# Cross-attention on one core: weighted sums one chunk later as a single block with 32-column max matmuls, and new orders on three engines

### Which function is being tuned?

```python
# x: 32 x 56 x 128; ctx: 32 x 1500 x 128; 16 heads of 8 in the cross attention
def _L0_xattn_ref(queries, keys, values, Wq, bq, Wk, bk, Wv, bv, Wo, bo):
    q = relu(queries @ Wq + bq); k = relu(keys @ Wk + bk); v = relu(values @ Wv + bv)
    q, k, v = (_split_heads(q), _split_heads(k), _split_heads(v))
    scores = einsum('bhqd,bhkd->bhqk', q, k) / sqrt(dk)
    attn = softmax(scores, axis=-1)
    y = einsum('bhqk,bhkd->bhqd', attn, v)
    return relu(y_merged @ Wo + bo)
...
x = x + _L0_xattn_ref(_layernorm(x), ctx, ctx, ...)
x = x + _L0_ffn_ref(_layernorm(x), ...)      # a small attention and 8 experts, untouched by the change
```

### Which lines change?

The weighted sums of a chunk, until now spread over the step of their own chunk, are all taken in the next step (`before`), alternating with max matmuls 0 to 3. These four are each issued as four matmuls of 32 columns of the array, where `q_max` is laid out as four groups of 28 columns padded to 32 (the maxima then lie on 128 partitions). `probs` has eight buffers instead of three. `keys` moves to the head of TensorE's step and `relu_keys` to the head of ScalarE's, `y_back` goes from the last place of step `k % 3 == 0` to step `k % 3 == 1`, the statistics from `k % 3 == 1` to `k % 3 == 2`, and context loads start one chunk earlier.

```diff
@@ TensorE
+                keys_of = t.k_stack[0:ROWS, kk % PERIOD, pair, :]
+                if pair < 4:
+                    for c in range(4):
+                        m = pe.matmul(m_bank[pair % 2][32 * c:32 * c + 32, 0:CH], q_max[:, kk // CPB % 2, pair, c, :],
+                                      keys_of, start=True, stop=True)
+                    m.then_inc(maxs_done, 1)
+                else:
+                    pe.matmul(m_bank[pair % 2][:, 0:CH],
+                              q_max[:, kk // CPB % 2, pair, :, :].rearrange("p c q -> p (c q)"), keys_of,
+                              start=True, stop=True).then_inc(maxs_done, 1)
...
@@ keys
                 if k % 3 == 1:
+                    wait(pe, yn_ready, 2 * i + k // 3)
+                if k % 3 == 2:
                     wait(pe, o_ready, 2 * i + k // 3)
                 if k % 3 == 0:
                     wait(pe, shift_ready, 2 * (2 * i + k // 3 + 1))
...
@@ TensorE step
+                before = (i if k else i - 1, k - 1 if k else PERIOD - 1)
+                keys(i, k)
+                for tile in range(NT):
+                    pv(*before, tile)
+                    max_scores(i, k, tile)
                 scores(i, k, 0)
-                max_scores(i, k, 0)
-                pv(i if k else i - 1, k - 1 if k else PERIOD - 1, 3)
-                max_scores(i, k, 1)
+                max_scores(i, k, 4)
+                y_back(i, k)
                 scores(i, k, 1)
+                y_turn(i, k)
+                max_scores(i, k, 5)
+                values(i, k)
+                max_scores(i, k, 6)
                 out_proj(i, k)
-                max_scores(i, k, 2)
-                pv(i, k, 0)
-                max_scores(i, k, 3)
-                keys(i, k)
-                max_scores(i, k, 4)
-                values(i, k)
-                max_scores(i, k, 5)
                 scores(i, k, 2)
-                y_turn(i, k)
-                max_scores(i, k, 6)
-                pv(i, k, 1)
+                max_scores(i, k, 7)
                 max_rows(i, k)
                 scores(i, k, 3)
-                max_scores(i, k, 7)
-                pv(i, k, 2)
-                y_back(i, k)
...
@@ ScalarE step
+                relu_keys(i, k)
+                exp(i, k, 0, 0)
+                exp(i, k, 0, 1)
+                exp(i, k, 1, 0)
+                exp(i, k, 1, 1)
+                turn_back(i, k)
+                exp(i, k, 2, 0)
+                exp(i, k, 2, 1)
+                shift_rows(i, k)
                 exp(i, k, 3, 0)
                 exp(i, k, 3, 1)
...
@@ VectorE step
             def step(i, k):
                 parts_of_max(i, k)
                 pair_max(i, k, 0)
+                statistics_a(i, k)
+                pair_max(i, k, 1)
+                statistics_b(i, k)
+                pair_max(i, k, 2)
+                statistics_c(i, k)
+                pair_max(i, k, 3)
                 finish_a(i, k)
-                pair_max(i, k, 1)
+                pair_max(i, k, 4)
+                pair_max(i, k, 5)
+                values(i, k)
+                pair_max(i, k, 6)
+                finish_b(i, k)
                 finish_c(i, k)
-                pair_max(i, k, 2)
-                statistics_a(i, k)
-                pair_max(i, k, 3)
-                statistics_b(i, k)
-                pair_max(i, k, 4)
-                statistics_c(i, k)
-                values(i, k)
-                pair_max(i, k, 5)
-                finish_b(i, k)
-                pair_max(i, k, 6)
                 pair_max(i, k, 7)
```

More of the change, by code:

```diff
@@ L45 @@
 EPS_LN, EPS_RMS = 1e-5, 1e-6
+NPR = 8
 GROUPS = [(0, 3, 0, 0, 0), (3, 3, 1, 0, 25), (6, 3, 2, 0, 50), (9, 3, 3, 0, 75),
@@ L109, in cross_attention @@
         kp = sb("kp", [D, 3, 3, CH], BF16)
[L110 to L115, removed]
+        probs = sb("probs", [128, NPR, H * SQ])
+        q_max = sb("q_max", [ROWS, 2, HP, 4, 32], BF16)
+        max_part = sb("max_part", [128, 2, HP, CPB])
+        neg_max = sb("neg_max", [128, HP])
+        max_res = sb("max_res", [128, HP])
+        max_cut = sb("max_cut", [128, HP, 3], BF16)
         y_raw = sb("y_raw", [128, YW])
@@ L206, in at, with steps @@
             return i * PERIOD + k
-        def steps(eng, step):
+        def steps(eng, step, unrolled=1):
             for k in range(1, PERIOD):
@@ L216, in steps @@
                 step(0, k)
-            with eng.Fori(1, NCH // PERIOD - 1) as i:
+            with eng.Fori(1, NCH // PERIOD - unrolled) as i:
                 for k in range(PERIOD):
                     step(i, k)
-            for k in range(PERIOD):
-                step(NCH // PERIOD - 1, k)
+            for i in range(NCH // PERIOD - unrolled, NCH // PERIOD):
+                for k in range(PERIOD):
+                    step(i, k)
         block = ctx.enter_context(nc.Block())
@@ L245, in step @@
                         stack_q(j // 2, j % 2, slice(B_FIRST, B), q_rest_stacked)
-                load_ctx(i, k + 6)
+                load_ctx(i, k + 7)
                 n = at(i, k + 5)
@@ L252, in step @@
                 if there(n):
+                    cut = n + 1 if k else (i + 1) * PERIOD
                     wait(sp, scores_done, 2 * NT * (n - 5))
-                    sp.wait_ge(kcut_ready, n + 1)
+                    sp.wait_ge(kcut_ready, cut)
                     for s in range(NSLOT):
@@ L293, in _ @@
             step(-1, 0)
-            steps(sp, step)
+            steps(sp, step, unrolled=2)
             for dst, src in ((t.g1[:, :], ins["g1"]), (t.g2[:, :], ins["g2"]), (t.ff_wq[:, :], ins["fWq"]),
@@ L311, in _ @@
             g.wait_ge(ident, 1)
+            g.memset(q_max[:, :, :, :, :], 0.0).then_inc(pool, 1)
             g.memset(t.q_stack[:, :, :, 0:B_FIRST, :].rearrange("p g h b q -> p (g h) (b q)").bitcast(U32), 0)\
@@ L322, in _ @@
             g.memset(t.q_turn[SHIFT:128, :, :], 0.0).then_inc(pool, 1)
-            g.wait_ge(pool, 2)
+            g.wait_ge(pool, 3)
             def step(i, k):
@@ L346, in step @@
                         g.wait_ge(q_stacked if b == 0 else q_rest_stacked, 16 * 2 * NSLOT)
-                    g.tensor_copy(grid(q_max[:, kb % 2, :]), q_rows(b)).then_inc(qmax_ready, 1)
+                    g.tensor_copy(q_max[:, kb % 2, :, :, 0:28].rearrange("p g c q -> p (g c) q"), quarters(b))\
+                        .then_inc(qmax_ready, 1)
                 b, kb = 2 * i + k // 3 + 1, k // 3 + 1
@@ L353, in grid, with quarters @@
                 return a.rearrange("p (g q) -> p g q", q=SQ)
+            def quarters(b):
+                a = t.q_stack[:, :, :, :, :].rearrange("p g h b (u q) -> p (g h) b u q", u=2)
+                if isinstance(b, int):
+                    return a[:, :, b, :, :]
+                return a[:, :, bass.ds(b, 1), :, :].rearrange("p g o u q -> p g (o u) q")
             def q_rows(b):
@@ L371, in exp @@
                     if half == 0:
-                        wait(a, pv_done, NT * n + tile - 2)
-                    a.activation(probs[0:TK, (NT * k + tile) % 3, HALF * half:HALF * (half + 1)],
+                        wait(a, pv_done, NT * n + tile - (NPR - 1))
+                    a.activation(probs[0:TK, (NT * k + tile) % NPR, HALF * half:HALF * (half + 1)],
                                  s_bank[j % 3][0:TK, 0:HALF], ACT.Exp, scale=SCALE).then_inc(probs_ready, 1)
@@ L381, in turn_back, with relu_keys @@
                     a.copy(ynT[:, :], bank_b[:, 0:SQ]).then_inc(ynT_ready, 1)
-            def step(i, k):
+            def relu_keys(i, k):
                 n = at(i, k + 6)
[L385 to L389, removed]
                 if there(n):
@@ L398, in step, with shift_rows @@
                         .then_inc(k1_ready, 1)
-                exp(i, k, 2, 0)
-                exp(i, k, 2, 1)
+            def shift_rows(i, k):
                 b = 2 * i + (k + 1) // 3
@@ L406, in step @@
                                bank[SHIFT:SHIFT + 3, 0:HALF]).then_inc(shift_ready, 1)
+            def step(i, k):
+                relu_keys(i, k)
[7 more added lines that the diff above has]
+                shift_rows(i, k)
                 exp(i, k, 3, 0)
@@ L443, in pair_max @@
                     v.tensor_reduce(max_part[:, kk // CPB % 2, pair, kk % CPB:kk % CPB + 1],
-                                    m_bank[pair % 2][0:PQ, 0:CH], AX_X, ALU.max).then_inc(max_read, 1)
+                                    m_bank[pair % 2][:, 0:CH], AX_X, ALU.max).then_inc(max_read, 1)
             def finish_a(i, k):
@@ L497, in statistics_a @@
                 b = 2 * i + k // 3 - 1
-                if k % 3 == 1 and there(b, B):
-                    r = slice(64, 64 + SQ) if k == 1 else slice(0, SQ)
+                if k % 3 == 2 and there(b, B):
+                    r = slice(64, 64 + SQ) if k == 2 else slice(0, SQ)
                     v.bn_stats(x_stats[r, :], x_new[r, :]).then_inc(stats_ready, 1)
@@ L511, in statistics_c @@
                 b = 2 * i + k // 3 - 1
-                if k % 3 == 1 and there(b, B):
```

(26 more changed lines are left out.)

### What does the profiler show before the change?

One profiled execution on the slowest core, in us unless ns is written; L12 is line 12 of the kernel. 1 busy time (PEld: TensorE's weight loads), 2 busy tenths in 40 slices (PEclk: granted clock), 3 DMA queues, 4 the chain that ended last, 5 costly groups with the idle time before them and its releaser, 6 DMA issues. The chain is left out here.

```text
span 1139.0 us, 31858 instructions
## 1 busy us (share of the span) xinstructions
PE 1013.4 (89%) x11130; PEld 689.9 (61%) x11130; DVE 863.6 (76%) x2029; ACT 591.0 (52%) x1169; POOL 409.8 (36%) x378
## 2 busy tenths in 40 slices
PE   1523899999999999999999999999999999488998
PEld 0311566666666666666666666666666666276665
DVE  7613677777777787778787877777877873888998
ACT  1200565666666656666665656666656566254221
POOL 6311444444444444444444444444444430201000
PEclk9755899999999999999999999999999999798999
DMA  3688787888788888888887788887888870000001
GB/s 79 73 100 102 114 117 114 117 116 114 108 120 113 116 113 113 114 117 114 115 116 108 113 117 114 115 116 109 118 113 116 113 103 5 21 2 1 22 21 32
DMA packets 109582, 107.23 MB, mean 94 GB/s; under 512 B 14281, under 2 KB 108617, under 8 KB 109545
## 3 DMA queue, kind: packets, MB, share of 16 engines
q1 hardware_dynamic: 109544, 106.74, 66.9%
HBM read 28.01 MB, written 0.92 MB: 25 GB/s over the span
## 5 line engine op out<-in xcount | busy, mean ns | idle before, releaser
L443 DVE TENSOR_REDUCE max_part<-m_bank 112x1 f32<-112x500 f32 x768 | 506.8, 674 | 188.3 <-PE m_bank L683 179.1
L373 ACT ACTIVATE probs<-s_bank 125x448 f32<-125x448 f32 x768 | 375.5, 541 | 191.5 <-PE s_bank L666 189.3
L683 PE MATMUL m_bank<-k_stack,q_max 96*112 96x500 bf16 x768 | 307.8, 404 | 39.5 <-DMA k_stack<-kp 21.1
L337 POOL TENSOR_TENSOR kp<-k,kp 128x500 bf16<-128x500 f32 x96 | 109.2, 1137 | 520.5 <-ACT kp L397 440.5
L699 PE MATMUL y_sum<-probs,v_aug 125*25 125x168 f32 (+1 forms) x4608 | 255.3, 296 | 0.2 <-ACT probs L373 0.2
L666 PEld LDWEIGHTS s_bank<-q_turn,k_stack 128*125 128x125 bf16 x3072 | 225.4, 138 | 44.0 <-issue 20.4
L666 PE MATMUL s_bank<-q_turn,k_stack 128*125 128x112 bf16 x3072 | 246.4, 223 | 1.1 <-ACT q_turn L405 0.6
L699 PEld LDWEIGHTS y_sum<-probs,v_aug 125*25 125x25 f32 (+1 forms) x4608 | 136.2, 100 | 104.9 <-issue 65.5
L683 PEld LDWEIGHTS m_bank<-k_stack,q_max 96*112 96x112 bf16 x768 | 100.4, 131 | 125.5 <-issue 57.5
L393 ACT ACTIVATE k<-bank_b,bk 128x500 f32<-128x500 f32 x96 | 65.1, 678 | 204.7 <-PE bank_b L715 204.7
L715 PE MATMUL bank_b<-cT,wk 128*128 128x500 f32 x192 | 101.2, 609 | 28.7 <-DMA cT<-in_ctx 28.7
(11 more groups left out here) (173 smaller groups left out, 809.1 us busy)
## 6 DMA issues: line engine op xcount, KB each, us to landing
k_stack<-kp SPq DMA_DIRECT2D x576, 125.0 KB, 4.6
cT<-in_ctx SPq DMA_DIRECT2D x96, 250.0 KB, 5.0
q_stack<-qp SPq DMA_DIRECT2D x12, 210.0 KB
w<-in_W SPq DMA_DIRECT2D x27, 64.0 KB, 2.0
k_stack<-k_stack SPq DMA_DIRECT2D x5, 250.0 KB, 22.9
out<-x SPq DMA_DIRECT2D x8, 112.0 KB
x<-in_x SPq DMA_DIRECT2D x2, 336.0 KB
x<-in_x SPq DMA_DIRECT2D x2, 112.0 KB
```

The source lines that it names most:

```text
L337: g.tensor_tensor(kp[:, k % 3, 1, :], k32[:, k % 2, :], kp[:, k % 3, 0, :], ALU.subtract)
L373: a.activation(probs[0:TK, (NT * k + tile) % 3, HALF * half:HALF * (half + 1)], s_bank[j % 3][0:TK, 0:HALF], ACT.Exp, scale=SCALE).then_in ...
L443: v.tensor_reduce(max_part[:, kk // CPB % 2, pair, kk % CPB:kk % CPB + 1], m_bank[pair % 2][0:PQ, 0:CH], AX_X, ALU.max).then_inc(max_read, 1)
L683: pe.matmul(m_bank[pair % 2][0:PQ, 0:CH], q_max[:, kk // CPB % 2, PQ * pair:PQ * (pair + 1)], t.k_stack[0:ROWS, kk % PERIOD, pair, :], sta ...
```

### What were the times without the change?

| what | value |
|---|---|
| median of 3 runs | 1141.08 us (1139.65 to 1141.21) |
| span of the profiled execution | 1139.0 us |
| TensorE matmul busy | 89% of the span, 99% or so of the slices with chunks |
| VectorE / ScalarE / GpSimd busy | 76% / 52% / 36% |
| max reduction, L443 (VectorE) | 768 times, mean 674 ns |
| exponential of half a tile, L373 (ScalarE) | 768 times, mean 541 ns |
| copy of half of the maxima rows, L405 (ScalarE) | mean 520 and 525 ns, two a batch |
| output of a batch, L486 to L491 (VectorE) | from 511.14 to 512.13 us |
| three statistics of a batch with three reductions between, L443 to L516 (VectorE) | from 512.13 to 515.86 us |
| the cuts of the maxima, L561 to L567 (VectorE) | from 518.52 to 519.26 us |
| all 24 max reductions and what lies between, one batch | 26.7 us (the same place of two batches: TensorE at 474.16 and at 500.88 us) |

### Faster or slower?

Slower: a run takes 2.7% more time than it did.

The changed kernel takes 1172.06 us (median of 4 runs, 1169.19 to 1173.72) against 1141.05 us before: 2.7% slower, ratio 1.0271 with a 95% interval of 1.0256 to 1.0287. The forecast was 1145 us. It held slower for a little likelier than faster (0.46 against 0.42), and the time lies at the very top of its range (1172).

The account below looks back on a forecast made before the run. TensorE was taken to bound the chunk stage, at 26.7 us a batch; -2.5 + 0.8 + 0.9 + 1.3 - 0.4 = +0.1 us a batch, some 3 us over 32 batches, plus 1 us for the last sums: 1145 us, range 1105 to 1172.

Parts of the forecast that it names:

- a sum of +0.1 us a batch: Chunk stage: -2.5 + 0.8 + 0.9 + 1.3 - 0.4 = +0.1 us a batch, some 3 us over 32 batches.
- The block was to save 2.5: TensorE's sums and max matmuls: 0.69 us a pair instead of 0.95, plus 0.2 entering and leaving; 2.5 us less a batch.
- The keys' wait for the normalised batch: Second chunk: keys wait for VectorE's normalisation, which starts after the copy of the values and a reduction; 0.8 us.
- The keys' wait for the copies of the maxima rows: First chunk: keys wait for both copies, behind two exponentials, against 1.5 us of TensorE work; 0.9 us.
- VectorE behind the block: Output, cuts of the maxima and statistics follow closely among reductions, with only two max banks; VectorE falls behind: 1.3 us.
- old waits that go: Waits that were there before the change and go with it: some 0.4 us a batch less.
- The forecast's way to the other side: VectorE and ScalarE keep up better than placed, half of the new waits vanish: 1098 us; chance of faster 0.42.

### Why the forecast held in direction and missed the size

The main cause: the block of sums and 32-column max matmuls saves TensorE time, and the new orders put TensorE into waits that give back more. Keys at the head of the step want a PSUM bank that the end of a batch and the maxima rows still hold, and score products follow each other so closely that they wait for ScalarE. With three changes of order (normalisation ahead of the copy of the values, statistics one chunk later, the half of the maxima rows in the keys' bank first), and the block kept, the kernel took 1111.9 us: 60 us less than the change as made, 29 us less than the kernel before. With full-width max matmuls in the same block it took 1168.6 us, so that the 32-column form is worth 57 us.

The forecast of slower came true, but the forecast hardly chose (0.46 against 0.42, with a sum of +0.1 us a batch between them), and errors of 0.8 to 1.0 us a batch in several of its terms partly cancelled. In that the direction was luck.

Term by term, in us a batch of three chunks (the chunk stage has 32 batches):

- The block was to save 2.5. A sum and a max matmul were taken as 0.95 us before and 0.69 us after. Before, the pair costs 0.90 on average (0.60 out of the sum, but 0.31 into it, not 0.35). After, 12 pairs with their exits take 8.65 unstalled, and entering the block from the keys costs 0.15 each time. So 10.8 went to 9.1: 1.7 saved. The mechanism was right, the term 0.8 too large, most of it because one row of 0.35 us, whose max matmul stood behind another product than most, was taken for all twelve. The Trainium skill, in TensorEngine Tiling (Array Packing), section Key Properties, says that changing the tiling mode drains the engine and that different tiles operate independently. The trace agrees with both as far as it goes: entering costs 0.09 us more from a max matmul (0.31 against 0.215) and 0.15 us more from the keys, and products of different tiles overlap.
- The keys' wait for the normalised batch was put at 0.8. Normalising before the copy of the values took away 0.96 of it, and 27 us of the time. Right.
- The keys' wait for the copies of the maxima rows was put at 0.9; the trace shows 0.58 (1.04 from scores to keys against 0.46). Right in kind. The figure does not follow from the durations that the forecast gave for it: two exponentials and two copies, 2.12, less 1.5 of TensorE work, is 0.62, which is near the trace. The rows themselves were missed: before, they ran in column tiles beside a sum and cost 0.22; now they stand alone and wait for the copy of the values, 0.79. With the keys' half first the kernel took 1157.6 us, 14.5 less.
- VectorE behind the block was put at 1.3 of new waits, against 0.4 of old waits that go. Moving the statistics took away 0.73 and 19 us. Nearly all of it lies in one batch of two, where a copy of mean and variance lasts 1.01 us and a max matmul then waits 0.83 us. But waits for late reductions, behind a copy of 0.88 us and a cut of the maxima of 0.79 us, came to 0.7 before the change too. So of the 0.9 that the forecast added on balance next to nothing came: the change moved this wait and hardly added to it.
- Not foreseen: score products wait for ScalarE. The second half of one reuses a bank whose exponential isn't done, now that only one max matmul lies between two score products; 0.46 us becomes 0.70 in four places of a batch and 0.59 in a fifth, 1.1 in all with what hides behind the waits above, against 0.1 before. That this wait is ScalarE's is shown for the last scores of a chunk alone, where a second max matmul in between brought 0.70 down to 0.49; for the others it is inferred from the same distance and from the waits of the weight loads, 9.2 us after against 1.8 before in the same 500 us.

So the step that failed is the sum. It set 2.5 us saved against 3.0 of new waits, and counted only 0.4 of old waits that go. Measured, 1.7 are saved and 1.3 of the old go (1.09 at the scores and 0.17 at the sums), but what stands after the change comes to 4.0: 2.03 ahead of the keys, 1.32 at other scores, 0.23 in the block, 0.31 at the rows, 0.09 at the output product. (In the last two, 0.09 each seems to be no wait: the distance from the max matmul is 0.306 instead of 0.215 even where nothing is seen to hold it.) With 0.3 more for rows that no longer run beside a sum and 0.2 less in other groups, that is +1.1 us a batch where +0.1 was forecast, 34 us against 3; 31 us were measured. The largest terms that it lacked are the 1.0 of ScalarE and the 0.6 of the rows.

The forecast's way to the other side was that half of the new waits vanish, 1098 us; it lay outside the forecast's own range. That it was no fancy is seen in the three changes of order: with them the same block runs at 1112 us. Of these 60 us, though, 19 come from a wait that the kernel before has as well. Without that repair some 1131 us would be left (an estimate: 1172.1 less 27 and 14.5), 10 us under the kernel before.

What stays open is what the statistics' new place would give in the kernel before, which no run tried, and how much the waits for ScalarE cost by themselves. With a second max matmul between the last two score products the distance fell from 0.70 to 0.49 us, but the keys of the third chunk then waited 0.3 to 0.4 us longer for the output of the batch, and the time fell by only 2.5 us, which is within the noise.

### What carries over to other kernels?

A group moved to the head of an engine's step takes with it every wait for its bank, and these must be placed against the other engines' orders, chunk by chunk: list who frees the bank in each chunk and what stands before that in the freeing engine. Where waits lie in different chunks, repair each in the order of the engine that releases it; such repairs added up here (60.5 us singly, 60.1 us together), until another holder of the same bank became the one that is waited for. Look for each wait in the kernel before as well: what is there in both is not what the change costs. And take the cost of a group from many places, not from one row: 0.35 against 0.31 us, twelve times, was a fifth of the expected gain.

### What did the runs show of the hardware?

A small copy on VectorE can be held up by GpSimd until a GpSimd instruction ends. The copy of 56x2 float32 takes 0.16 us where GpSimd is idle. Where it falls on a GpSimd operation of 1.14 us it ends just behind it: in the changed kernel at 482.22 us, the GpSimd operation at 482.19; in the other batch at 509.59, GpSimd at 509.57:

```profile
508.43 1.14 POOL L342 TENSOR_TENSOR k_res<-k,kp 128x500 f32<-128x500 f32 x1
...
509.31 0.28 DVE L533 COPY mv<-mv_new 56x2 f32 x1
```

The kernel before shows the same at 514.97 us (0.88 us, to 515.85; GpSimd to 515.82), and there an operation on 112x8 numbers with two operands in SBUF (L567) took 0.79 us instead of 0.17, from 491.47 to 492.26, beside a GpSimd copy that ended at 492.23. The reductions of the same engine, which read PSUM, take 0.66 to 0.68 us throughout, whatever GpSimd does. The Trainium skill, in SBUF — State Buffer, section Who interferes with whom, states this as an exclusive lock on a pair of ports that a copy can want and a reduction never does, held for the whole instruction; the trace agrees, 0.02 to 0.03 us after the end of the holder. The delay depends on where the copy falls in GpSimd's operation: 0.28 and 1.01 us in alternate batches of one kernel.

Column tiles take products of different types side by side: bfloat16 products of 500 columns started in two tiles 0.08 us before float32 sums started in the others. A sum alone costs 0.60 us from start to start, a sum and four such 32-column products 0.72 us, a sum and one full-width product 0.91 us.
